# A new order of five engine queues: tile shapes of TensorE put together, a gate series in two halves

## The chip, the cores and the metric

The kernel runs on one core of a Trainium2 chip. The metric is device time in microseconds (us) of one execution, start to end, as the median of several runs. A profile is taken of one execution, with every instruction of each engine: TensorE (PE, its weight loads PEld), VectorE (DVE), ScalarE (ACT), GpSimd (POOL) and SyncE (SP).

## What is computed

The input is 2 sequences of 4096 tokens with 1024 channels, 8192 tokens in all. Cut to what matters:

```python
# attention layer, x: [2, 4096, 1024]
shift = silu(causal_depthwise_conv(x, conv_w, taps=4) + conv_b)
r, k  = split(shift @ in_proj_w.T, 2)                # 64 columns each
u     = sigmoid(x @ ch_gate_w0.T @ ch_gate_w1.T + ch_gate_b1) * x
mg    = shift @ mem_gate_w.T + mem_gate_b
sel, tau = softplus(mg[..., :64]), sigmoid(mg[..., 64:])
g     = -sel * tau
k     = k / max(norm(k), 1e-12) * sel ** tau
S_t   = exp(g_t)[:, None] * S_{t-1} + k_t[:, None] * u_t[None, :]   # over tokens, S: 64 x 1024
o_t   = r_t @ S_t / 8
y     = layernorm(x + o + shift * residual_weight)
# feed-forward layer: per token a cluster, then a tile out of 64, by the signs of layernorm(y)
xn    = layernorm(y) * ln_gamma + ln_beta
tile  = argmax over the best cluster of (sign(xn) @ tile_sigs.T)
xs    = the 16 channels of xn that belong to the tile
u     = (xs - min over the tile's tokens) / (max - min)    # then a spline look-up per channel
out   = layernorm(2 * y + scatter(spline(u) * output_scale[tile]))
```

## The kernel before

The tokens are 32 groups of 256 (`T`), each of two chunks of 128. For a group the kernel transposes the tokens (`fill`, TensorE L483, out by ScalarE `x_out` L829), convolves them (`tap0` on ScalarE L866, three more rounds per block on VectorE, `conv_round` L1211, 12 operations for each half of the channels), and takes the silu (L875). TensorE makes the gate's inner product (`t_blocks` L513) and its outer one (`gate_product` L525 and L526, two halves for each of two chunks), whose tanh (ScalarE L844) VectorE multiplies on the tokens (`gate` L1225). The `projection` (L600) makes r, k and mg from shT, with tiles of 64 columns. VectorE then computes softplus and log-sigmoid of mg by a series: `gates_ratio` (L1263), the square on ScalarE (L953), and `gates_atanh` (L1268 to L1273), five operations on 128 x 256 in which each waits for the one before; `log_tau` and `select` (L1278, L1285) read its two halves.

The recurrence runs in chunks: a scan over the log decays (`sum_decay`, L1304), differences of it on GpSimd (`differences`, L1576 to L1579), their exponentials on ScalarE (`key_scale` L976, `decay_exp` L983, `level_exp` L990), scaled reads and keys on VectorE (`reads_scaled` L1355, `keys_scaled` L1364, `chunk_decay` L1345), the `scores` of six levels on TensorE (L545, L548, tiles of 64 rows), masked by VectorE (`masked`, L1235 and L1237) and put together by GpSimd (`assemble`, L368, seven operations). `out_products` (L562, L564) and `out_reads` (L578, 64 rows) accumulate o into the PSUM tile OB, `states` (L586, 64 columns) and `decay` (L1249) carry the state S on. ScalarE copies OB out (`y_out` L856), GpSimd takes its mean (`mean`, L1616), ScalarE the squares (`squares`, L882), GpSimd the statistics (`statistics`, L1594 to L1603). VectorE makes the normed tokens (`normed` L1371), TensorE turns them (`y_turned` L493), ScalarE takes the signs (`signs` L893), TensorE the keys (`keys`, L500 and L503), VectorE the tile (`best_key` L1378, `choice` L1384 to L1391), GpSimd fetches the 16 channels (`gather`, L1628 and L1631) and works them up (`collect`). SyncE loads a group (L383), stores it (L391, L392) and copies the scaled reads (`spread`, L399).

Each engine runs its own queue in order. The order is written by hand: a function `step(g, p)` per engine calls these operations for different groups, `of(s)` being group g - s, and `pipeline` unrolls a few steps and then runs a loop with two steps in its body, for groups of even and odd number:

```python
lead = (stages + 3) // 2
for g in range(2 * lead):
    step(g, g % 2)
with eng.Fori(lead, looped) as pair:
    step(pair * 2, 0)
    step(pair * 2 + 1, 1)
```

ScalarE's functions lie in two tables; `tables(SILU_AND_TANH)` and `tables(EXP_AND_LOG)` load them (L819), each once per step. What waits for what between engines is a semaphore per result: `wait` and `done` for a result of this group, `earlier` for one of an earlier group. Behind the loop the last groups drain in an order of their own, with the tables of minima and maxima per tile (`extremes`, columns `EXT_ENDS`) on VectorE between them. A second phase then looks up the splines, adds, normalizes and writes the output.

## Time and profile before

| | |
|---|---|
| runs | 1232.28, 1232.66, 1232.77 us; median 1232.66 us |
| profiled execution: span | 1230.0 us |
| busy in the span: PE, DVE, ACT, POOL | 1084.2, 1091.6, 936.7, 840.5 us |
| ACT_TABLE_LOAD (L819) | 66, 1283 ns each |

Times in a row of the trace are from the start of the span. A row of an order of work gives the start, the busy time of the group of instructions, the engine, the line, the operation, the output and inputs by the program's names, their shapes, and how many instructions it holds; in brackets the idle time of that engine ahead of it and what released it. Matmuls are pipelined, so that one begins before the one ahead has ended; the distance between two starts is what an instruction costs there.

### The profile page before, as it was taken

To read this page: it belongs to the slowest core of one execution; us is meant where nothing else is said; L and a number is where in the kernel's file an instruction comes from. 1 tells how busy PE (TensorE), PEld (TensorE's weight loads), DVE (VectorE), ACT (ScalarE), POOL (GpSimd) and SP (SyncE) were. 2 spreads that over 40 slices of the span, in tenths; PEclk is the share of its full clock that TensorE was granted. 3 is DMA by queue.
4 is the path that set the end of the run, shared out by engine and by line. 5 is a ranking of instruction groups with operands and counts; after the bars stand their busy time and mean duration, and the time that the engine had idled before them with its cause. 6 is when DMAs were issued, how large, how long until landed. Compare 5 with 4: busy or idle time off the path is not lost. (4 is left out here: it accounts for less than half of the span.)

```text
span 1230.0 us, 31439 instructions
## 1 busy us (share of the span) xinstructions
PE 1084.2 (88%) x9273; PEld 721.2 (59%) x9278; DVE 1091.6 (89%) x2549; ACT 936.7 (76%) x1804; POOL 840.5 (68%) x1647
## 2 busy tenths in 40 slices
PE   7789999999999999999999999999999997744410
PEld 5556666666666666666666666766666664421000
DVE  5798999999999999999999999999999998988864
ACT  5668888888888888888888888888888875525863
POOL 3236777777777777777777777777777775635675
PEclk9899999999999999999999999999999997766555
DMA  5112223322322223333332232232323222969999
GB/s 150 40 71 96 99 97 110 109 108 108 108 100 96 98 106 108 108 108 108 108 108 108 108 108 108 108 108 108 108 108 108 108 75 75 388 245 353 415 419 383
DMA packets 63651, 174.89 MB, mean 142 GB/s; under 512 B 11435, under 2 KB 22643, under 8 KB 63606
## 3 DMA queue, kind: packets, MB, share of 16 engines
q1 hardware_dynamic: 52118, 149.33, 32.7%
q10 hardware_dynamic: 5984, 23.07, 4.6%
q0 software_dynamic: 5504, 1.94, 1.0%
q8 instruction: 21, 0.34, 0.1%
q14 instruction: 24, 0.20, 0.0%
HBM read 69.06 MB, written 101.04 MB: 138 GB/s over the span
## 5 line engine op out<-in xcount | busy, mean ns | idle before, releaser
L1211 DVE SCALAR_TENSOR_TENSOR acc<-xT_all,cw_sb,acc 128x256 f32<-128x256 f32 x768 | 325.1, 489 | 0.7 <-ACT acc L866 0.7
L368 POOL TENSOR_TENSOR AT<-AT,Wm 128x128 f32<-128x128 f32 x210 | 126.0, 600 | 81.7 <-DVE AT L1237 67.6
L1576 POOL TENSOR_TENSOR X<-bb 128x64 f32<-128x64 f32 x224 | 117.6, 530 | 56.0 <-DVE bb L1304 48.1
L525 PE MATMUL WKB<-w_sb,tS 128*128 128x512 f32 x256 | 139.6, 627 | 8.7 <-ACT tS L836 4.3
L513 PE MATMUL PR<-xT_all,w_sb 128*128 128x256 f32 x512 | 139.1, 395 | 0.2 <-issue 0.2
L866 ACT ACTIVATE acc<-xT_all,cb_sb,cw_sb 128x256 f32<-128x256 f32 x256 | 132.3, 592 | 0.3 <-DVE xT_all L1197 0.3
L600 PEld LDWEIGHTS PR<-shT,w_mg_sb 128*64 128x64 f32 x2048 | 110.9, 137 | 26.9 <-issue 26.9
L600 PE MATMUL PR<-shT,w_mg_sb 128*64 128x128 f32 x2048 | 126.4, 276 | 0.0
L1628 POOL DMA_INDIRECT gsl<-y_ring,gix x64 | 79.8, 1247 | 65.0 <-DVE gix L1391 54.9
L562 PE MATMUL OB<-th_all,AT 128*128 128x512 f32 x256 | 123.9, 606 | 0.0
L893 ACT ACTIVATE sg<-TS,bet,gam 128x256 f16<-128x256 f32 x244 | 122.9, 557 | 0.7 <-PE TS L493 0.6
L600 PE MATMUL PR<-shT,w_rk_sb 128*64 128x128 f32 x2048 | 122.7, 273 | 0.0
L513 PEld LDWEIGHTS PR<-xT_all,w_sb 128*128 128x128 f32 x512 | 88.3, 192 | 56.7 <-issue 49.1
L829 ACT ACTIVATE xT_all<-TS 128x512 f32<-128x512 f32 x128 | 76.2, 596 | 57.8 <-PE TS L483 49.8
L600 PEld LDWEIGHTS PR<-shT,w_rk_sb 128*64 128x64 f32 x2048 | 114.0, 137 | 0.0
L882 ACT ACTIVATE sq<-y_all,nm 128x1024 bf16<-128x1024 f32 x64 | 73.7, 1151 | 50.3 <-POOL nm L1616 48.0
L1219 DVE SCALAR_TENSOR_TENSOR zT_all<-shT,rw_sb,xT_all 128x256 f32<-128x256 f32 x256 | 106.5, 476 | 0.0
L1631 POOL DMA_INDIRECT gbs<-gb_table,gix x64 | 91.0, 1421 | 21.1 <-issue 21.1
L483 PE MATMUL TS<-ident,xin_all 128*128 128x128 f32 x512 | 81.0, 282 | 13.4 <-POOL prior L1544 6.2
L819 ACT ACT_TABLE_LOAD x66 | 84.7, 1283 | 3.4 <-POOL ident L1522 2.3
L1225 DVE SCALAR_TENSOR_TENSOR th_all<-th_all,xin_all 128x1024 f32<-128x1024 f32 x64 | 80.8, 1262 | 0.0
L483 PEld LDWEIGHTS TS<-ident,xin_all 128*128 128x128 f32 x512 | 61.8, 143 | 32.0 <-issue 17.4
(273 smaller groups left out, 2680.6 us busy)
## 6 DMA issues: line engine op xcount, KB each, us to landing
xin_all<-in_x SPq DMA_DIRECT2D x32, 1024.0 KB, 4.9
y_ring<-y_all SPq DMA_DIRECT2D x32, 1024.0 KB, 4.2
y_scratch<-y_all SPq DMA_DIRECT2D x32, 1024.0 KB, 6.4
own<-y_scratch SPq DMA_DIRECT2D x5, 2048.0 KB, 17.7
rows<-y_scratch SPq DMA_DIRECT2D x4, 2048.0 KB, 13.5
out<-rows ACTq DMA_DIRECT2D x8, 1024.0 KB, 18.0
out<-own ACTq DMA_DIRECT2D x6, 1024.0 KB, 19.2
RX<-RE SPq DMA_DIRECT2D x128, 32.2 KB
```

The source lines that it names most:

```text
L368: q.tensor_tensor(late, late, Wm[:, :, l, :].rearrange("p c (n h) -> p c n h", h=h), ALU.add)\
L483: i = pe.transpose(TX[:, (blk % 2) * T + c * P:(blk % 2) * T + (c + 1) * P], xin[b][:, c, blk * P:(blk + 1) * P], ident[:])
L513: i = pe.matmul(PR[:, 0:T], w0_sb[:, blk, :], xT[b][:, blk, HIST:HIST + T], start=(blk == 0), stop=(blk == NB - 1))
L525: pe.matmul(WK[h][:], tS[b][:, chunk_cols(c)], w1_sb[:, half_cols(h)], start=True, stop=False)
L562: pe.matmul(OB[:, half_cols(h)], AT[:, c, :], th[b][c][:, half_cols(h)], start=(c == 0), stop=False)
L600: i = pe.matmul(PR[chunk_rows(c), (at + n) * CH:(at + n + 1) * CH], w[:, blk, n * M:(n + 1) * M], shT[:, blk, chunk_cols(c)], start=(opens ...
L866: nc.scalar.activation(acc[:, blk, :], xT[b][:, blk, 0:T], ACT.Identity, scale=cw_sb[:, blk, 0:1], bias=cb_sb[:, blk:blk + 1]).then_inc(e_ ...
L893: nc.scalar.activation(sg[:, blk, :], at[:, (blk % 2) * T:(blk % 2 + 1) * T], ACT.Sign, scale=gam[:, blk:blk + 1], bias=bet[:, blk:blk + 1 ...
L1211: v.scalar_tensor_tensor(acc[:, blk, :], xT[b][:, blk, i:i + T], cw_sb[:, blk, i:i + 1], acc[:, blk, :], ALU.mult, ALU.add).then_inc(e_con ...
L1219: v.scalar_tensor_tensor(zT[b][:, blk, :], shT[:, blk, :], rw_sb[:, blk:blk + 1], xT[b][:, blk, HIST:HIST + T], ALU.mult, ALU.add).then_in ...
L1576: q.tensor_tensor(x_late, b_late, ref, ALU.subtract)
L1631: q.indirect_dma_start(gbs[b][:, c, :], None, gb_table, bass.IndirectOffsetOnAxis(ap=gix[b][:, 0, c:c + 1], axis=0))\
```

## The change

- TensorE's step has a new order. Before, a step held the scores, then full tiles, states, full tiles, states, full tiles, reads, full tiles, reads, full tiles, half the projection, full tiles, the other half. Now both states stand together, the reads of chunk 1 stand ahead of all four projection calls, and the scores ahead of the reads of chunk 0. For that the scores and the reads of chunk 0 are made a step earlier, the reads of chunk 0 open the accumulation in OB and the products close it (`READ_OPENS`); the gate products of chunk 1 are made a step later.
- `gates_ratio` and `gates_atanh` are split into two halves of 128 columns that alternate: 12 operations on 128 x 128 instead of six on 128 x 256. `log_tau` and `select` wait each for its own half.
- VectorE, ScalarE, GpSimd have a new order too. On VectorE the conv rounds of the next group stand ahead of the scan, `normed` of both chunks stand together behind `keys_scaled`, and `choice` is cut into three calls placed apart. ScalarE's step loads four tables instead of two, begins with `y_out(1)` and `squares(1)` and ends with the silu of its newest group. On GpSimd the mean of chunk 1 and the statistics follow the differences; the gather is a step later.
- `turned`, which gave `y_turned` other PSUM tiles in the last groups, is gone. `EXT_ENDS` has other columns. `pipeline` unrolls three pairs on every engine, and each engine's drain is written out anew (not shown).

```diff
-    EXT_ENDS = (4, 8, 34, 44, 52, 60, 64)
+    EXT_ENDS = (8, 16, 32, 48, 56, 62, 64)
+    READ_OPENS = (True, False)
...
-                    v.tensor_tensor(gw1[:], grw[:], ge[:], ALU.mult).then_inc(e_gw1.sem, 1)
+                    for n in range(2):
+                        v.tensor_tensor(gw1[:, n, :], grw[:, n, :], ge[:, n, :], ALU.mult).then_inc(e_gw1.sem, 1)
...
                     for j in (3, 2, 1):
-                        wait(dve, e_gq, k, 3 - j)
-                        v.scalar_tensor_tensor(grw[:], grw[:], ATANH[j], gl[:], ALU.add, ALU.mult).then_inc(e_gq.sem, 1)
+                        for n in range(2):
+                            wait(dve, e_gq, k, 2 * (3 - j) + n)
+                            v.scalar_tensor_tensor(grw[:, n, :], grw[:, n, :], ATANH[j], gl[:, n, :], ALU.add, ALU.mult)\
+                                .then_inc(e_gq.sem, 1)
```

The new steps, with the group g - s that each call works on in brackets (a call before and after is the same function):

```
TensorE before: scores(3) fill2(1) squares_sum(2) k_turned(3) t0(1) fill3 t1(1) states0(3) t2(1)
  y0(4) states1(3) t3(1) y1(4) products0(3) y2(4) reads0(3) gate0(1) y3(4) gate1(1) reads1(3)
  keys(4) products1(3) fill0(0) gate2(1) projection x2(1) gate3(1) fill1(0) projection x2(1)
TensorE after: gate2(2) fill2(1) gate3(2) t0(1) fill3(1) t1(1) k_turned(3) y0(4) t2(1) squares_sum(2)
  t3(1) y1(4) products0(3) y2(4) states0(3) states1(3) y3(4) products1(3) keys(4) reads1(3)
  projection x4(1) fill0(0) gate0(1) gate1(1) fill1(0) scores(2) reads0(2)
VectorE after: log_tau(2) conv(0; 1,2,3)(1) select_floor step_decay norm_max gate0(2) conv(1; 1,2)(1)
  sum_decay(2) decay0(3) gate1(2) conv(1; 3)(1) decay1(3) log_select log_gate log_scale(2) residual0(1)
  chunk_decay(2) best_key(4) key_norm(2) choice_cluster choice_tile(4) read_key reads_scaled(2)
  choice_row(4) keys_scaled(2) normed0(3) history(0) normed1(3) gates_ratio residual1(1)
  masked0 masked1(2) gates_atanh select(1)
ScalarE after: y_out1 squares1(3) EXP_AND_LOG key_scale decay_exp level_exp(2) gates_in keys_in(1)
  x_out0(0) gates_abs gates_exp reads_in gates_log gates_inverse(1) SILU_AND_TANH tanh0 gates_square
  tanh1(1) x_out1(0) key_squares(1) tap0(0) x_out2(0) tanh2 tanh3(1) x_out3(0) EXP_AND_LOG tau_exp(1)
  signs0(3) tap0(0) signs1(3) keT_out(2) norm_log sel_log(1) y_out0(2) signs2(3) squares0(2) signs3(3)
  t_out(0) SILU_AND_TANH silu0 silu1(0)
GpSimd after: gather(3) assemble(1) collect(3) statistics_kept(2) mean0(1) differences(0) mean1(1)
  statistics(1)
```

The old step of VectorE, for comparison, began with normed1(4), gates_atanh(2), decay0(3), log_tau, select, select_floor, step_decay, sum_decay(2) and only then the conv rounds of (1); that of GpSimd was statistics(2), assemble(1), collect(3), differences(0), mean0(1), statistics_kept(2), gather(2), mean1(1); that of ScalarE had SILU_AND_TANH ahead of its tanh, silu, y_out1 and squares, and EXP_AND_LOG ahead of the rest, with key_scale and level_exp of (1) at its end.

## Rows read from the trace of the kernel before

**Rows 1.** Order of work of VectorE at both ends of the loop.
```profile
38.84 0.42 DVE L1304 TENSOR_TENSOR_SCAN bb<-ones,gn 128x128 f32<-128x128 f32 x1
...
65.59 0.27 DVE L1137 TENSOR_REDUCE sgn<-y_all 128x8 f32<-128x128 f32 x1
...
71.24 0.29 DVE L1268 TENSOR_SCALAR grw<-gl 128x256 f32<-128x256 f32 x1
...
74.99 0.42 DVE L1304 TENSOR_TENSOR_SCAN bb<-ones,gn 128x128 f32<-128x128 f32 x1
...
995.17 0.42 DVE L1304 TENSOR_TENSOR_SCAN bb<-ones,gn 128x128 f32<-128x128 f32 x1
...
1017.22 0.62 DVE L1235 TENSOR_TENSOR Wm<-SC,mask 128x448 f32<-128x448 f32 x1 [1.19 <-PE TS L548]
```

**Rows 2.** Table by windows, one period: busy of PE, PEld, DVE, ACT, POOL; PEclk.
```profile
520.00:551.70 31.70, 31.70 (x282) 21.79 (x281) 29.34 (x68) 26.59 (x55) 23.82 (x47) 1.00 0.29 105
```

**Rows 3.** Order of work of TensorE in that period.
```profile
530.73 1.02 PE L525 MATMUL WKB<-w_sb,tS 128*128 128x512 f32 x2
531.59 0.38 PE L526 MATMUL WKB<-b_split,ones_bf 96*128 96x512 bf16 x1
...
553.91 1.13 PE L578 MATMUL OB<-S,RX 64*128 64x512 f32 x4
554.97 1.12 PE L525 MATMUL WKB<-w_sb,tS 128*128 128x512 f32 x2
555.94 0.38 PE L526 MATMUL WKB<-b_split,ones_bf 96*128 96x512 bf16 x1
```

**Rows 4.** Order of work of ScalarE in that period.
```profile
526.58 1.06 ACT L990 ACTIVATE E<-X 128x1024 f32<-128x1024 f32 x1
527.65 1.28 ACT L819 ACT_TABLE_LOAD   x1
528.95 0.60 ACT L844 ACTIVATE th_all<-WKB 128x512 f32<-128x512 f32 x1
...
536.89 1.15 ACT L882 ACTIVATE sq<-y_all,nm 128x1024 bf16<-128x1024 f32 x1 [1.52 <-POOL nm L1616]
537.95 0.19 ACT L882 ACTIVATION_READ_ACCUMULATOR sq<-y_all,nm 128x1 f32 x1
```

**Rows 5.** Order of work of VectorE in that period, and one row of the drain.
```profile
529.24 3.25 DVE L1211 SCALAR_TENSOR_TENSOR acc<-xT_all,cw_sb,acc 128x256 f32<-128x256 f32 x8
...
535.60 1.21 DVE L1355 TENSOR_TENSOR RE<-E,rr 128x1024 f32<-128x1024 f32 x1
536.74 1.66 DVE L1219 SCALAR_TENSOR_TENSOR zT_all<-shT,rw_sb,xT_all 128x256 f32<-128x256 f32 x4
...
544.74 0.81 DVE L1371 TENSOR_SCALAR yn<-y_all,nm,st 128x1024 f32<-128x1024 f32 x1
...
547.51 1.82 DVE L1271 SCALAR_TENSOR_TENSOR grw<-grw,gl 128x256 f32<-128x256 f32 x3
...
550.51 0.28 DVE L1278 SCALAR_TENSOR_TENSOR xs<-xs,grw 128x128 f32<-128x128 f32 x1
550.71 0.32 DVE L1285 SCALAR_TENSOR_TENSOR sel<-xs,grw 128x128 f32<-128x128 f32 x1
...
1022.48 1.34 DVE L1271 SCALAR_TENSOR_TENSOR grw<-grw,gl 128x256 f32<-128x256 f32 x3
```

**Rows 6.** Order of work of GpSimd in that period.
```profile
520.38 0.88 POOL L1576 TENSOR_TENSOR X<-bb 128x64 f32<-128x64 f32 x2 [0.43 <-DVE bb L1304]
...
526.51 0.37 POOL L1616 TENSOR_TENSOR nm<-ysum,consts 128x1 f32<-128x1 f32 x1
...
530.13 1.33 POOL L1628 DMA_INDIRECT gsl<-y_ring,gix  x1 [1.68 <-DVE gix L1391]
...
538.40 1.18 POOL L1594 TENSOR_TENSOR st<-ssm,consts 128x2 f32<-128x2 f32 x1 [1.54 <-ACT sq L882]
...
544.96 4.68 POOL L368 TENSOR_TENSOR AT<-AT,Wm 128x128 f32<-128x128 f32 x7 [1.65 <-DVE AT L1237]
```

More of the change, by code:

```diff
@@ L346, in own, with pipeline @@
                 return k, k % 2
[L348 to L350 removed]
+            def pipeline(eng, step, lead, looped=NG // 2):
                 for g in range(2 * lead):
@@ L355, in pipeline @@
                     step(pair * 2 + 1, 1)
-                for g in range(2 * looped, ends):
-                    step(g, g % 2)
             def assemble(eng, q, k, b):
@@ L725, in choice_turned @@
+                    if live(g, 2):
+                        after(e_at0[1], g - 3)
+                        scores(*of(2))
+                        after(e_y[1], g - 3)
+                        ends((e_y[0], g - 3),)
+                        out_reads(0, *of(2))
+                pipeline(pe, step, 3)
                 def choice_turned(f):
@@ L1438, in step @@
+                    if live(g, 4):
+                        choice_row(*of(4))
+                    if live(g, 2):
                         keys_scaled(*of(2))
-                        chunk_decay(*of(2))
-                        reads_scaled(*of(2))
+                    if live(g, 3):
+                        normed(0, *of(3))
+                    if live(g, 0):
+                        history(*of(0))
+                    if live(g, 3):
+                        normed(1, *of(3))
                     if live(g, 1):
-                        residual(0, *of(1))
@@ L1443, in step @@
-                        gate(0, *of(1))
+                        gates_ratio(*of(1))
                         residual(1, *of(1))
-                    if live(g, 2) and not last:
+                    if live(g, 2):
                         masked(0, *of(2))
-                    if live(g, 1) and not last:
-                        norm_max(*of(1))
-                    if live(g, 2) and not last:
                         masked(1, *of(2))
-                    if live(g, 3) and not last:
-                        normed(0, *of(3))
@@ L1453, in step @@
-                    if live(g, 1) and not last:
-                        gates_ratio(*of(1))
+                    if live(g, 1):
+                        gates_atanh(*of(1))
+                        select(*of(1))
                     if first(g - 2):
@@ L1457, in step @@
                         spline_tables()
-                pipeline(dve, step, NG + 1, 4)
+                pipeline(dve, step, 3)
+                log_tau(*own(LAST - 1))
+                select_floor(*own(LAST - 1))
+                conv_round(0, 1, *own(LAST))
+                norm_max(*own(LAST - 1))
+                conv_round(0, 2, *own(LAST))
+                step_decay(*own(LAST - 1))
+                conv_round(0, 3, *own(LAST))
+                conv_round(1, 1, *own(LAST))
+                conv_round(1, 2, *own(LAST))
+                log_select(*own(LAST - 1))
+                sum_decay(*own(LAST - 1))
+                log_gate(*own(LAST - 1))
+                log_scale(*own(LAST - 1))
+                conv_round(1, 3, *own(LAST))
+                decay(0, *own(LAST - 2))
+                decay(1, *own(LAST - 2))
+                gate(0, *own(LAST - 1))
+                best_key(*own(LAST - 3))
+                choice_cluster(*own(LAST - 3))
+                residual(0, *own(LAST))
+                residual(1, *own(LAST))
+                choice_tile(*own(LAST - 3))
+                choice_row(*own(LAST - 3))
+                gate(1, *own(LAST - 1))
+                gate(0, *own(LAST))
+                key_norm(*own(LAST - 1))
+                chunk_decay(*own(LAST - 1))
+                reads_scaled(*own(LAST - 1))
+                read_key(*own(LAST - 1))
+                keys_scaled(*own(LAST - 1))
+                normed(0, *own(LAST - 2))
+                normed(1, *own(LAST - 2))
                 masked(0, *own(LAST - 1))
                 masked(1, *own(LAST - 1))
+                gates_ratio(*own(LAST))
                 assemble(dve, v, *own(LAST - 1))
-                norm_max(*own(LAST))
-                gates_ratio(*own(LAST))
                 gates_atanh(*own(LAST))
+                log_tau(*own(LAST))
                 select(*own(LAST))
-                log_tau(*own(LAST))
-                select_floor(*own(LAST))
                 step_decay(*own(LAST))
                 sum_decay(*own(LAST))
-                decay(0, *own(LAST - 1))
-                for c in range(CPG):
-                    normed(c, *own(LAST - 2))
+                select_floor(*own(LAST))
+                norm_max(*own(LAST))
                 log_select(*own(LAST))
```

633 lines of the change are left out of this document (365 added, 268 removed).

## The prediction, made before the result was known

> **What bounds the kernel now.** I read the page first, then a table by windows over one period of the loop, then the order of work of each engine in that period, and last the two ends of the loop. The period is the distance between two scans of VectorE (L1304): from 74.99 for group 1 to 995.17 for group 30 it is 920.2/29 = 31.73 us [rows 1]. In a window of one period TensorE is busy for 31.70 of 31.70 us, VectorE for 29.34, ScalarE for 26.59 and GpSimd for 23.82, at a granted clock of 1.00, which is the level of 2.4 GHz [rows 2]. So TensorE sets the period, at full clock, and the other engines have 2.4, 5.1 and 7.9 us of room. Some 920 of the 1230.0 us of the profiled span are the loop; the lead-in, the drain and the second phase are the rest. The span is 2.7 us short of the median of the runs (1232.66); the sum below is made on the span and the 2.7 are added at the end.
>
> **TensorE loses work.** Each visit to a 64-row or 64-column stretch costs time at both ends. Four reads of the state (L578, 64 rows) take 553.91 to 554.97 = 1.06 us, where a gate product with the same columns takes 530.73 to 531.59 = 0.86; the product right behind the reads takes 554.97 to 555.94 = 0.97 [rows 3]. That is 0.20 + 0.11, and with the instruction ahead of the visit, which gives up to 0.1, 0.3 to 0.4 per visit. The period now holds 13 changes of tile shape, the new order has 7, so three visits go: 3 x 0.35 = 1.06 us. Nothing is added on TensorE, so its own period becomes 31.7 - 1.06 = 30.6.
>
> **The other engines gain work.** ScalarE switches its table four times per group instead of twice: 2 x 1.28 [rows 4], so 26.6 becomes 29.2 of a possible 30.6. The load ends at 528.93 and the next activation starts at 528.95 [rows 4], so I price a switch at 1.29. The Trainium skill ("ScalarE: Activation LUTs", What ACT_TABLE_LOAD costs) gives the same load, 1283 ns, and adds a drain of about 1.4 us to every switch; the row shows 0.02 us after the load, and nothing of the sum goes by that drain.
>
> On VectorE the six operations of the gate series on 256 columns become twelve on 128. Away from GpSimd's series a 256-column operation takes 1.34/3 = 0.45, and a 128-column one starts 0.20 after the last (550.51 to 550.71), so the halves themselves cost nothing: 12 x 0.20 = 2.4 against 6 x 0.45. Beside the seven operations of L368 on GpSimd (4.68 us) the same 256-column operation takes 1.82/3 = 0.61, that is 0.16 more [rows 5, 6]. How a 128-column one fares there no row shows: the bounds are no loss (2.4) and 0.27 per operation of GpSimd (4.3); I take about 0.14 each, nearest to the row, and get 3.4.
>
> **A new ring.** What the order of the queues does is worth more than both. One turn of the following chain is one group, since every link is either a wait for data or the queue order on one engine:
> 1. The scan of group k ends; GpSimd computes the differences, then the mean of chunk 1, which now stands behind them: 520.38 to 526.51 is 6.13 for the first and 0.37 for the second, with 0.07 to start: 6.57 [rows 6].
> 2. ScalarE's step now begins with the squares of chunk 1, which wait for that mean, and the table load, the key scale, the decay and the level exponentials are queued behind it: 1.25 (537.95 + 0.19 - 536.89, with the reading of its sum) + 1.29 + 0.3 + 0.3 + 1.06 [rows 4] = 4.2. The two of 0.3 have 128 columns; I take them for a little over the 0.2 of VectorE's.
> 3. VectorE waits for these exponentials, and so in its order come reads_scaled 1.14, choice_row 0.10, keys_scaled 1.14, normed 0.73, history 0.20, normed 0.73, gates_ratio in halves 0.40, residual 1.58 and both masked 1.47 (0.53 and 0.20 per chunk): 7.5 [rows 5, 1].
> 4. The series in halves, select and log_tau: 3.4, from above.
> 5. The first conv rounds of four blocks, 12 x 0.41 = 4.9, which stood behind the scan before.
> 6. select_floor, step_decay and norm_max 0.67, a gate product 1.18 (the shape of reads_scaled: between its distance and its duration), eight conv rounds 3.2 and the scan 0.42: 5.5 [rows 5, 1]. Of these the norm_max, the gate product and the conv rounds too now stand ahead of the scan.
>
> Sum: 6.57 + 4.2 + 7.5 + 3.4 + 4.9 + 5.5 = 32.1 us. Its ends are 30.3 (no loss beside GpSimd, -1.0, and some ten durations taken at the distance to the next start in place of their end, -0.8) and 33.8 (0.27 in every operation of the series, +0.9, and 0.1 to 0.2 more at each of five hand-overs between engines, +0.8). This is over TensorE's 30.6, so I take **32.1 as the new period**: TensorE would idle 1.5 us per group, at the out_products, which wait for GpSimd's L368 series; VectorE would idle some 3 us ahead of chunk_decay.
>
> **What stands just beside the ring.** The statistics on GpSimd now follow the squares at once and the normed of VectorE wait for them: 538.40 to 543.31 (544.96 less its wait of 1.65) is 4.9 us, against 2.95 of ScalarE and 2.4 of VectorE between the squares and the first normed: hidden by 0.4 us. The gather moves one step later on GpSimd, between choice_row and L368: 530.13 to 536.45 (538.40 less its wait of 1.54 and the mean) is 6.3 us, and from choice_row to the end of the masks it is 6.2; behind the statistics it may end 0.5 to 1 us late [rows 6]. L368 and then the out_products are late by that, which TensorE's 1.5 us of idle time hides; without that cover they would cost up to 1 us per turn. The reads of the state open chunk 0's accumulation a step earlier, the same four matmuls, in TensorE's idle time. The split choice is the same three small operations. SyncE issues in the loop what it issued before, in the same order.
>
> **The ends of the loop.** The first scan stands at 38.84 [rows 1]. Ahead of it come now the conv rounds 4.9, norm_max 0.2, gate 1.18 and conv 3.2, and halves and a table load add 1.6: 49.9. The first turn lacks the squares (1.25), the mean (0.37) and both normed (1.46), since there is no group before; it contains the one-time sign and table work, 65.59 to 71.24 = 5.65 [rows 1], less waits at hand-overs. 32.1 - 3.1 + 5.5 = 34.5, so scan 1 stands at 84.4 against 74.99: **+9.4**. Then 29 turns: 29 x (32.1 - 31.73) = **+10.7**. Behind scan 30 the mask of group 30 starts now at 1017.22, 22.05 later [rows 1]; in the drain's new order the way there is 6.57, then 4.1 on ScalarE (squares, one tanh, the load, the level exponentials), 2.6 for the scaled reads and keys with two small operations, and 2.4 for both normed and the wait for the scores, which shows as 1.19 in the same place now: 15.7, so **-6.3**. The rest of the drain has the same work, with the extremes cut at other columns, two instead of four behind the last choice; I take **+1** for the last series of halves. The second phase is untouched. Together 1230.0 + 9.4 + 10.7 - 6.3 + 1 + 2.7 = **1247 us**.
>
> **Rivals.**
> - *The ring stays under TensorE* (the other side: faster). For it: TensorE is gapless now, and five of the ring's durations are of operations slowed by GpSimd beside them, which could fall elsewhere. Against it: the sum must be 1.45 too long. It decides when the turn falls below 30.6; at 30.6 to 31.2 the loop gains 29 x 0.5 to 1.1, and the same ends give 1204 to 1221. Chance 0.22. Between it and the forecast, at 31.2 to 31.7 per turn, lies 1222 to 1236, chance 0.17.
> - *VectorE and GpSimd hinder each other more.* Twelve small operations, each waiting for one two places ahead, meet seven of L368: at 0.27 each, and the same in the conv rounds, the turn is about 33, and the time 1262 to 1280. For it: the 0.16 per operation that the trace shows. Chance 0.11. The Trainium skill ("SBUF — State Buffer", Who interferes with whom) has a VectorE operation with two SBUF inputs and a GpSimd operation that reads SBUF shut each other out for the whole instruction; strictly that would be 7 x 0.60 = 4.2 in place of 1.0, an estimate of 35.3 per turn, but the 0.16 shows much less.
> - *A table switch costs twice its load.* One of the four loads lies in the ring. Were ScalarE held for 2.6 instead of 1.29, the turn would be 33.4 and the time 1285. Against it: 0.02 us between load and next activation [rows 4]. Chance 0.04.
> - *ScalarE becomes the bound.* If it kept its 5.1 us of stalls beside 29.2 of work the period would be 34.3, the time 1305 or more. Against it: most of its stalls are waits that the new order places elsewhere. Chance 0.03.
>
> **How the numbers follow.** The forecast case is a turn of 31.7 to 32.6, 1236 to 1262, chance 0.43. About 0.2% (2.5 us) is what a measurement of this kernel can tell from no change. Faster by more than that: the first rival's 0.22 and 0.10 of the middle case, 0.32; within it 0.08 (the upper part of the middle case); slower 0.60. The range leaves out the fast end of the first rival and the slow cases beyond 1268, about one in ten on each side: 1211 to 1268.
>
> **What would show it.** Scans 32.1 apart; in the table by windows TensorE busy for about 30.6 of it, its gap ahead of L562 with GpSimd's AT as releaser; VectorE idle about 3 us ahead of L1345 with ScalarE's E as releaser; ScalarE's squares (L882) released by GpSimd's mean; four loads of 1.28 per group; the second scan near 84. It would be wrong if TensorE stays gapless and the scans are below 31, or if the mean is not what releases the squares.

## The result and the profile after

The changed kernel takes 1333.55 us (median of 4 runs, 1327.76 to 1341.99), the kernel before on the same chip 1232.47: a ratio of 1.083 (95% interval 1.078 to 1.087). The direction was forecast, the size was not: 1247, with a range up to 1268.

The page of the profile after, its parts on engines and DMA queues and one group of part 5 (the execution profiled lies at the upper end of the runs, with a span of 1340.3):

```profile
PE 1108.5 (83%) x9278; PEld 756.6 (56%) x9278; DVE 1083.5 (81%) x2741; ACT 1026.2 (77%) x1868; POOL 830.2 (62%) x1647
...
q14 instruction: 84, 0.69, 0.2%
...
L877 ACT ACT_TABLE_LOAD x130 | 166.8, 1283 | 4.6 <-POOL ident L1656 2.3
```

VectorE and GpSimd are no busier than before and TensorE by 24 us, so most of the 110 us more are waiting. Of ScalarE's 90 more, 82 are the 64 table loads that are new, 1.28 each. The second line is easily passed over: a DMA queue that carries instructions moved 84 packets, and 24 in the kernel before.

VectorE's order of work after, at both ends of the loop and in one turn of it (start, busy time, engine, line, operation; in brackets the idle time ahead and its releaser; to be read against [rows 1]):

```profile
49.90 0.42 DVE L1392 TENSOR_TENSOR_SCAN bb<-ones,gn 128x128 f32<-128x128 f32 x1
...
83.86 0.41 DVE L1392 TENSOR_TENSOR_SCAN bb<-ones,gn 128x128 f32<-128x128 f32 x1
...
641.60 0.41 DVE L1392 TENSOR_TENSOR_SCAN bb<-ones,gn 128x128 f32<-128x128 f32 x1
...
651.84 0.15 DVE L1433 COPY RE<-E 128x1 f32<-128x1 f32 x1 [2.97 <-ACT E L1041]
...
662.82 0.55 DVE L1373 SCALAR_TENSOR_TENSOR sel<-xs,grw 128x128 f32<-128x128 f32 x1
668.00 0.29 DVE L1366 SCALAR_TENSOR_TENSOR xs<-xs,grw 128x128 f32<-128x128 f32 x1 [4.64 <-issue]
668.21 4.83 DVE L1293 SCALAR_TENSOR_TENSOR acc<-xT_all,cw_sb,acc 128x256 f32<-128x256 f32 x12
...
677.80 0.42 DVE L1392 TENSOR_TENSOR_SCAN bb<-ones,gn 128x128 f32<-128x128 f32 x1
...
1102.87 0.41 DVE L1392 TENSOR_TENSOR_SCAN bb<-ones,gn 128x128 f32<-128x128 f32 x1
...
1120.48 0.62 DVE L1317 TENSOR_TENSOR Wm<-SC,mask 128x448 f32<-128x448 f32 x1 [0.62 <-PE TS L551]
```

The first two scans are where they were forecast (49.9 and 84.4). The wait of some 3 us for ScalarE's exponentials is there too. But at 663.37 VectorE stops for 4.64 us, released by nothing that the profile shows. This comes back in every second turn, always ahead of `xs` (L1366). `sel` is the last operation of the loop's body on VectorE and `xs` the first of the next pass, so the gap lies where the loop jumps back. The table of windows of the turn without a gap and of the turn with it (busy of PE, PEld, DVE, ACT, POOL; granted clock; DMA share; GB/s; against [rows 2]), and then VectorE's waits from 240 to 1000 us (us in total, times, longest):

```profile
607.70:641.60 33.90, 31.69 (x283) 22.27 (x282) 29.63 (x74) 31.02 (x60) 23.26 (x48) 1.00 0.28 98
641.60:677.80 36.20, 32.26 (x274) 22.70 (x272) 28.21 (x74) 27.62 (x53) 22.69 (x47) 0.91 0.25 93
```

```profile
DVE RE L1433 <- ACT E L1041: 72.0, 21, 3.9
DVE xs L1366 <- issue: 51.9, 11, 5.0
```

TensorE is late by the gap too: ScalarE waits 3.24 us for that `xs`, TensorE for ScalarE's signs, and then it runs some work at a lower clock. Its order of work (against [rows 3]):

```profile
669.60 1.11 PE L496 MATMUL TS<-ident,yn 128*128 128x128 f32 x4 [3.06 <-ACT sg L951]
670.51 3.62 PE L566 MATMUL OB<-th_all,AT 128*128 128x512 f32 x4
...
678.42 1.88 PE L566 MATMUL OB<-th_all,AT 128*128 128x512 f32 x4
```

After 3.06 us without work the same four products take 3.62 us instead of 1.88, and the granted clock of the window is 0.91, between the two levels: part of it ran at 1.2 GHz (0.50 from 670 to 674 us).

ScalarE at the start of its step, in the next turn (against [rows 4]): the squares are released by GpSimd's mean, as forecast, and the activation behind the table load begins 0.02 us after its end.

```profile
685.65 1.15 ACT L940 ACTIVATE sq<-y_all,nm 128x1024 bf16<-128x1024 f32 x1 [0.54 <-POOL nm L1750]
686.71 0.19 ACT L940 ACTIVATION_READ_ACCUMULATOR sq<-y_all,nm 128x1 f32 x1
686.91 1.28 ACT L877 ACT_TABLE_LOAD   x1
688.21 0.40 ACT L1034 ACTIVATE nl<-nl,ln_fix 128x128 f32<-128x128 f32 x1
```

Where the time is, in profiled executions (us; the padded kernel is the first experiment):

| | before | forecast | after | after, padded |
|---|---|---|---|---|
| scan 1 | 74.99 | 84.4 | 83.86 | 84.53 |
| a turn, mean of 29 | 31.73 | 32.1 | 35.14 | 33.00 |
| scan 30 to the end | 234.8 | 229.5 | 237.4 | 235.3 |
| span | 1230.0 | 1244.8 | 1340.3 | 1276.9 |

So almost all of the miss lies in the loop's turn.

### The profile page after: what moved, and what is told of

It reads as the page before. It is cut to its first block and busy times, and to the rows that moved or that the text cites. A ratio compares the mean times of both kernels' runs of the same rounds, so it can differ in the third digit from the quotient of the medians.

```text
span 1340.3 us, 31641 instructions
## 1 busy us (share of the span) xinstructions
PE 1108.5 (83%) x9278; PEld 756.6 (56%) x9278; DVE 1083.5 (81%) x2741; ACT 1026.2 (77%) x1868; POOL 830.2 (62%) x1647
## 5 line engine op out<-in xcount | busy, mean ns | idle before, releaser
L608 PE MATMUL PR<-shT,w_rk_sb 128*64 128x128 f32 x2048 | 139.1, 294 | 20.6 <-ACT shT L933 20.6
L1750 POOL TENSOR_TENSOR nm<-ysum,consts 128x1 f32<-128x1 f32 x62 | 51.3, 828 | 163.0 <-ACT y_all L914 163.0
L608 PEld LDWEIGHTS PR<-shT,w_rk_sb 128*64 128x64 f32 x2048 | 126.5, 149 | 45.1 <-ACT shT L933 33.8
L566 PE MATMUL OB<-th_all,AT 128*128 128x512 f32 x256 | 134.9, 654 | 1.0 <-ACT y_all L914 1.0
L362 POOL TENSOR_TENSOR AT<-AT,Wm 128x128 f32<-128x128 f32 x210 | 110.7, 527 | 33.7 <-DVE AT L1319 19.2
L1710 POOL TENSOR_TENSOR X<-bb 128x64 f32<-128x64 f32 x224 | 83.6, 379 | 71.6 <-DVE bb L1392 70.1
L496 PE MATMUL TS<-ident,yn 128*128 128x128 f32 x512 | 85.5, 292 | 49.2 <-ACT sg L951 48.0
L608 PE MATMUL PR<-shT,w_mg_sb 128*64 128x128 f32 x2048 | 118.4, 274 | 0.0
L496 PEld LDWEIGHTS TS<-ident,yn 128*128 128x128 f32 x512 | 58.9, 146 | 89.4 <-ACT sg L951 85.8
L1712 POOL TENSOR_TENSOR X<-bb 128x64 f32<-128x64 f32 x192 | 104.7, 545 | 0.0
L1762 POOL DMA_INDIRECT gsl<-y_ring,gix x64 | 72.4, 1132 | 44.8 <-issue 28.7
## 6 DMA issues: line engine op xcount, KB each, us to landing
out<-rows ACTq DMA_DIRECT2D x8, 1024.0 KB, 17.7
```

The source lines that it names most:

```text
L362: q.tensor_tensor(late, late, Wm[:, :, l, :].rearrange("p c (n h) -> p c n h", h=h), ALU.add)\
L496: i = pe.transpose(to[:, (blk % 2) * T + c * P:(blk % 2) * T + (c + 1) * P], yn[c][:, blk * P:(blk + 1) * P], ident[:])
L566: pe.matmul(OB[:, half_cols(h)], AT[:, c, :], th[b][c][:, half_cols(h)], start=opens, stop=False)
L608: i = pe.matmul(PR[chunk_rows(c), (at + n) * CH:(at + n + 1) * CH], w[:, blk, n * M:(n + 1) * M], shT[:, blk, chunk_cols(c)], start=(opens ...
L1712: q.tensor_tensor(x_early, ref, b_early, ALU.subtract)
```

## The experiments

**1. Where VectorE's loop lies among its instructions.** In the turn with the gap the trace has instruction transfers of 8192 bytes on VectorE's queue at 658.79, 663.81, 666.19 and 668.67; between 240 and 960 us there are 54 of them, and one in the kernel before. In the compiled program an instruction has 64 bytes, so that a transfer brings 128. The loop's body has 277 instructions after the change (272 before), waits and counters included, and begins on the last instruction of a block of 128: it touches four blocks. Before, it begins at the 92nd of a block and touches three. The theory: a loop over three blocks stays loaded, one over four is fetched anew in each pass. Its rival: the gap is a wait of the new order that the profile doesn't name. Two kernels, neither of which changes the loop: the changed one with four stores of one element ahead of VectorE's queue (the loop then begins at the fourth instruction of a block, three blocks), and the kernel before with 34 of them (the loop begins at the 126th, four blocks).

```diff
+                for n in range(4):       # after_pad4; range(34) in before_pad34
+                    v.memset(spare[:, n:n + 1], 0.0)
                 v.memset(S[0][:], 0.0).then_inc(s_cv, 1)
```

> The changed kernel with four one-element memsets of a tile that nobody reads, put ahead of VectorE's queue where it waits for its first loads anyway (14 us). Theory 1 (instruction fetch): in the changed kernel VectorE's loop begins on the last instruction of a block of 128 instructions (8192 bytes), covers four such blocks, and has them fetched again in every pass (five instruction transfers per two groups, 4.6 us of idle time ahead of L1366). Four instructions more move its begin into the next block, it covers three, and the transfers and the 4.6 us go: no instruction transfer on that queue in the loop, scans about 33.3 us apart as in the first turns of the changed kernel (32.4, 33.2, 33.4) in place of 35.1, time 1333 - 29 x 1.8 = about 1280 us. Theory 2 (a wait of log_tau that the profile does not name): four instructions far ahead change nothing, 1333 us plus or minus 6, and the 4.6 us stay.

> The kernel before with 34 such memsets, which move the begin of its VectorE loop to the last three instructions of a block, so that its 272 instructions cover four blocks instead of three. Theory 1: the kernel before gets what the changed one has, five instruction transfers per pass and a gap of some 4.6 us on VectorE once per two groups; VectorE has 2.4 us of room per group there, but TensorE has none, so between 0 and 2.3 us per group, I expect about 1: 1262 us (1235 to 1300). Theory 2: 1232 us, no gap and no transfers in the loop.

Measured: after_pad4 1279.18 us, ratio to before 1.038 (1.036 to 1.040); before_pad34 1263.12, ratio 1.025 (1.023 to 1.026). Four stores save 54.4 us, 34 cost the old kernel 30.8. Windows of two turns of after_pad4, then VectorE's waits in before_pad34 from 240 to 960 us and its page's line on instruction transfers:

```profile
614.14:646.88 32.74, 31.41 (x281) 22.12 (x280) 29.39 (x75) 29.34 (x57) 22.77 (x47) 1.00 0.28 102
646.88:680.04 33.16, 31.09 (x281) 22.15 (x280) 29.62 (x74) 29.32 (x57) 23.34 (x47) 1.00 0.28 100
```

```profile
DVE yn L1374 <- issue: 22.2, 11, 2.1
DVE grw L1271 <- issue: 14.1, 11, 1.3
```

```profile
q14 instruction: 85, 0.69, 0.2%
```

In after_pad4 the gap is gone, TensorE's clock is 1.00 in both turns, and one instruction transfer is left between 240 and 960 us. These two turns are 65.90 where they were 70.10. (Passes differ: over the 29 turns the two profiles lie 62 us apart, where the medians of the kernels lie 54.4 apart.) In before_pad34 the gaps appear in a kernel whose order is the old one. The theory stands, the rival falls. The Trainium skill ("Runtime: NRT & Kernel Launch", Instruction fetch mechanics) has most engines hold two blocks of 16 KiB, and a taken branch to an instruction outside them wait for a transfer. That the jump back costs a transfer agrees with the traces. The transfers of this queue are half that size: a loop over three of them stayed loaded and one over four, 32 KiB in all, did not. No run tells whether four would stay if they lay otherwise.

**2. What is left without the transfers: the gate series.** after_pad4 still turns in 33.00 instead of 32.1. One suspect was the series in halves: back to 256 columns in the new order (after_pad40_whole, 40 stores, three blocks), and halves alone in the old order (before_halves, 20 stores, three blocks).

```diff
-                    for n in range(2):
-                        v.tensor_scalar(grw[:, n, :], gl[:, n, :], ATANH[4], None, ALU.mult).then_inc(e_gq.sem, 1)
+                    v.tensor_scalar(grw[:], gl[:], ATANH[4], None, ALU.mult).then_inc(e_gq.sem, 1)
...
```

> The changed kernel with the gate series on 256 columns again (six operations, as before the change) and 40 memsets, so that its VectorE loop of 271 instructions begins early in a block. Theory 1 expects no instruction transfers in the loop here either. What is compared is after_pad4: if the halves cost nothing as the prediction had it (2.4 to 3.4 against 6 x 0.45 to 0.61), the two agree within 8 us; if each of the twelve small operations costs 0.1 us more than half of a large one (rival: a fixed cost per operation), this one is 29 x 1.2 = 35 us faster; if the alternation of halves hides the latency between dependent operations, it is up to 29 x 1 us slower.

> The kernel before with the gate series in two halves and nothing else of the change, and 20 memsets so that its loop of 287 instructions on VectorE covers three blocks. VectorE has 2.4 us of room per group there: the prediction's view (halves cost nothing away from GpSimd, about 1 us beside it, off the path of the kernel before) expects 1232 us within 3; rival (each small operation costs 0.1 us more, and the wait between VectorE and GpSimd reaches TensorE): up to 1.2 us per group, 1265 us.

Measured: after_pad40_whole 1275.03, ratio 1.034 (1.032 to 1.035), turn 32.81; before_halves 1240.43, ratio 1.004 (1.003 to 1.006), turn 32.01. The halves cost some 4 us in the new order and 4.6 in the old one (the kernel before took 1235.87 beside before_halves, on the same chip): a loss, but not the 29 x 0.9 = 26 that are looked for.

**3. What is left: GpSimd beside VectorE.** Summed row by row, a turn of after_pad4 has the forecast's steps 1, 2 and 6 within 0.3 us and step 3 0.4 longer; the largest difference lies in the conv rounds. VectorE there, and GpSimd beside it (two views of after_pad4; against [rows 5, 6]):

```profile
633.20 0.35 DVE L1355 TENSOR_SCALAR grw<-gl 128x128 f32<-128x128 f32 x2
...
635.35 0.55 DVE L1376 SCALAR_TENSOR_TENSOR sel<-xs,grw 128x128 f32<-128x128 f32 x1
635.82 0.28 DVE L1369 SCALAR_TENSOR_TENSOR xs<-xs,grw 128x128 f32<-128x128 f32 x1
636.02 6.09 DVE L1296 SCALAR_TENSOR_TENSOR acc<-xT_all,cw_sb,acc 128x256 f32<-128x256 f32 x12
642.03 0.21 DVE L1382 TENSOR_SCALAR gl<-sel 128x128 f32<-128x128 f32 x1
```

```profile
634.20 0.98 POOL L1768 DMA_INDIRECT gbs<-gb_table,gix  x1 [0.30 <-issue]
635.20 4.21 POOL L363 TENSOR_TENSOR AT<-AT,Wm 128x128 f32<-128x128 f32 x7
```

The twelve conv rounds take 6.01 us, forecast 4.9. GpSimd's seven additions start only when the gather is issued, 1.9 us after the masks (633.28), so they lie beside the conv rounds rather than beside the series. In the next turn they start 0.7 us after the masks (666.24) and lie beside the series (VectorE, then GpSimd):

```profile
666.17 0.35 DVE L1355 TENSOR_SCALAR grw<-gl 128x128 f32<-128x128 f32 x2
...
669.80 5.48 DVE L1296 SCALAR_TENSOR_TENSOR acc<-xT_all,cw_sb,acc 128x256 f32<-128x256 f32 x12
675.20 0.21 DVE L1382 TENSOR_SCALAR gl<-sel 128x128 f32<-128x128 f32 x1
```

```profile
666.95 4.43 POOL L363 TENSOR_TENSOR AT<-AT,Wm 128x128 f32<-128x128 f32 x7
```

Series and conv rounds take 642.03 - 633.20 = 8.83 us in the first turn and 675.20 - 666.17 = 9.03 in the second. So the time of the gather decides where the additions are paid for, and hardly how much. To try whether it is the additions, short_assemble is after_pad4 with these additions cut to 8 of 64 columns of a chunk, waits and order kept:

```diff
-                    q.tensor_tensor(late, late, Wm[:, :, l, :].rearrange("p c (n h) -> p c n h", h=h), ALU.add)\
+                    n, m = max(cut // (2 * h), 1), min(cut // 2, h)
+                    add = Wm[:, :, l, :].rearrange("p c (n h) -> p c n h", h=h)
+                    q.tensor_tensor(late[:, :, 0:n, 0:m], late[:, :, 0:n, 0:m], add[:, :, 0:n, 0:m], ALU.add)\
```

> Leaves out part of the computation: in the loop each of GpSimd's seven additions of assemble touches 8 of the 64 columns of a chunk, so that it is short; waits, counts and the order of all queues stay. If the conv rounds of the forecast's step 5 are long only because GpSimd's additions run beside them, the twelve rounds fall from 5.4 to 6.0 to about 4.9, and the three operations ahead of them, the end of the series and the two that read its halves, from 2.8 to 3.6 to about 2.5: the turn falls from 33.0 to some 31.9, and the time from 1279 to 1248. If those steps are long for another reason, the turn stays at 32.6 or more and the time above 1268.

Measured: 1237.65, ratio 1.005 (1.003 to 1.007), turn 31.46: the turn fell by 1.54, more than the 1.1 expected. The same stretch of VectorE in short_assemble, in a turn of the second kind (the additions start 0.7 us after the masks), then in one of the first, and a window of a turn:

```profile
637.85 0.35 DVE L1357 TENSOR_SCALAR grw<-gl 128x128 f32<-128x128 f32 x2
...
640.04 0.30 DVE L1371 SCALAR_TENSOR_TENSOR xs<-xs,grw 128x128 f32<-128x128 f32 x1
640.27 4.90 DVE L1298 SCALAR_TENSOR_TENSOR acc<-xT_all,cw_sb,acc 128x256 f32<-128x256 f32 x12
645.09 0.21 DVE L1384 TENSOR_SCALAR gl<-sel 128x128 f32<-128x128 f32 x1
```

```profile
606.37 0.36 DVE L1357 TENSOR_SCALAR grw<-gl 128x128 f32<-128x128 f32 x2
...
613.70 0.21 DVE L1384 TENSOR_SCALAR gl<-sel 128x128 f32<-128x128 f32 x1
```

```profile
618.54:649.93 31.39, 31.23 (x284) 22.39 (x282) 27.85 (x74) 29.50 (x57) 21.48 (x47) 1.00 0.29 106
```

Series and conv rounds take 645.09 - 637.85 = 7.24 us against 9.03 with the full additions, and 613.70 - 606.37 = 7.33 against 8.83. So what was cut from GpSimd's seven additions costs VectorE 1.8 us in the one kind of turn and 1.5 in the other. The additions themselves take 4.43 and 4.21 us whole and 2.62 and 2.66 cut, so they are shorter by as much; the 2.6 us that are left cost the conv rounds next to nothing (4.81 in short_assemble). The changed kernel itself bears this out: in its turn with the gap the additions run in the gap (662.65 to 666.4), and the conv rounds that follow take 668.21 to 672.96, 4.75 us. The additions also end earlier for TensorE in short_assemble, which is busy for 31.23 of 31.39; the differences between the stretches of VectorE don't depend on that.

**4. Taking work off the ring.** Gate products and the table load stand on the ring; these kernels move them, one at a time and together (all on three blocks). gate0 puts the gate product of chunk 0 from ahead of the second conv rounds to behind residual0; gate0b puts it behind decay0 and, on ScalarE, moves y_out of chunk 1 between the two silu calls; gate1 moves the product of chunk 1 behind residual0 and loads each group in two chunks. The suffix load puts the table load ahead of the squares and both normed behind residual1, drain stands for the exchange of experiment 5, whole for the series of 256 columns; gate1_load and gate1_load_whole have that exchange too.

```diff
                         norm_max(*of(2))
-                        gate(0, *of(2))
...
+                        gate(0, *of(2))          # gate0: ahead of chunk_decay; gate0b: behind decay0
                         chunk_decay(*of(2))
...
+                    tables(EXP_AND_LOG)          # ..._load
                     if live(g, 3):
                         squares(1, *of(3))
-                    tables(EXP_AND_LOG)
```

> The changed kernel with eight memsets as in after_pad4, and one call of VectorE moved: the gate product of the first chunk (1.14 us) from ahead of the scan to behind residual 0, where VectorE sits idle for 3 us in every group. Ring theory: the period of 32.96 us that is left without the instruction transfers is the ring of the prediction (scan, differences, mean, squares, exponentials, scaled reads and keys, series, conv rounds, scan), so 1.14 us off the ring comes off every turn: 31.8 us, 1279 - 29 x 1.14 = 1246 us. Rival (the period is set by ScalarE, busy 29.8 us with four table loads, or by TensorE's order): 1279 us, and the idle time only moves.

> As gate0, and on ScalarE the table load goes ahead of the squares of chunk 1, into the 0.8 us in which they wait for the mean, instead of behind them; on VectorE gates_ratio and residual 1 go ahead of both normed, so that these do not wait for the statistics. Ring theory: 0.8 us of the 1.28 of the load are hidden, so the turn falls to about 31.0 (TensorE's own 30.6 to 31.3 may be the floor): 1246 - 29 x 0.8 = 1223 us, under the kernel before. If a table load costs ScalarE about 1.4 us more than its row, wherever it stands, the gain is the same 0.8 or more. Rival as in gate0: no change, 1279.

> As gate0_load, and in GpSimd's drain the differences of the last group go ahead of collect of the fourth last, which waits 4.3 us for a gather's transfer while the scan of the last group is already there (scan at 1065.9, differences from 1071.3 on in after_pad4; VectorE then waits 5.0 us at reads_scaled). Theory: 5 us off the drain: 1218 us. Rival (the drain is bound by the minima and maxima on VectorE, which only move forward): no change against gate0_load.

> gate0 once more without what it made late: there the load of the next group on SyncE waited for the moved gate product and TensorE's fill for the load. Now the gate product of chunk 0 stands right behind decay 0 (1 us behind the scan), so that the load goes out 1 us later than in after_pad4 and not 6; and since the last conv rounds end 1.1 us later, ScalarE copies OB (y_out of chunk 1) between its two silu calls instead of behind them, so that the mean and the squares are as early as before. Ring theory: 1.14 us off every turn, 31.8 us, 1279 - 33 = 1246 us. Rival (the period is set by ScalarE's four loads or by TensorE): 1279 us.

> gate0b with ScalarE's load of the exponentials ahead of the squares of chunk 1, in the time in which they wait for the mean, and with gates_ratio and residual 1 ahead of both normed on VectorE. Ring theory: up to 1.28 us of the load leave the ring, 0.8 at least: turn 30.6 to 31.0, 1213 to 1223 us, faster than the kernel before. Rival: another chain (the gather and L368 on GpSimd behind the statistics, then TensorE up to the next scores) takes over at 31.5 to 33, 1240 to 1280 us.

> The changed kernel with eight memsets as in after_pad4 and the gate product of chunk 1 moved from 1 us behind the scan, where GpSimd is in its differences, to behind residual 0, where GpSimd has nothing to do with VectorE; the load of a group is cut into its two chunks, so that the first goes out early and only half of it waits for the moved product. Theory (ring, and a gate product holds up one operation of the differences for its whole length, as gate0b showed: 1.34 us there became 2.49): that operation falls from 1.34 to some 0.3, the differences from 6.1 to 5.0 us, and the turn by the same 1.1: 31.8 us, 1279 - 32 = 1247 us. Rival 1 (the ring is not what sets the period): 1279 us. Rival 2 (the fill waits for the second half of the load): 1260 to 1300, with a wait of TensorE for a transfer in the trace.

> gate1, and with it the load of the exponentials ahead of the squares, gates_ratio and residual 1 ahead of both normed (as in gate0b_load, 0.6 to 0.8 us per turn), and the exchanged drain (4.4 us). Ring theory: turn 31.0 to 31.2, 1279 - 29 x 1.9 - 4.4 = about 1220 us, faster than the kernel before. Rival (the gather and L368 behind the statistics, and TensorE's chain behind them, take over): 1235 to 1250.

> gate1_load with the gate series on 256 columns again. after_pad40_whole was 4 us faster than after_pad4 and before_halves 4.6 us slower than the kernel before, so 4 us less than gate1_load: about 1216 us; rival (no difference now that L368 lies beside the conv rounds): equal within 2 us.

| kernel | us | ratio to before (95%) | turn |
|---|---|---|---|
| gate0 | 1335.78 | 1.082 (1.079 to 1.085) | 34.85 |
| gate0_load | 1365.46 | 1.106 (1.104 to 1.108) | 35.83 |
| gate0_load_drain | 1364.21 | 1.104 (1.101 to 1.106) | 35.97 |
| gate0b | 1279.20 | 1.037 (1.035 to 1.038) | 32.95 |
| gate0b_load | 1261.53 | 1.023 (1.021 to 1.024) | 32.37 |
| gate1 | 1289.55 | 1.046 (1.042 to 1.050) | 33.24 |
| gate1_load | 1299.34 | 1.053 (1.052 to 1.055) | 33.80 |
| gate1_load_whole | 1292.72 | 1.048 (1.046 to 1.050) | 33.50 |

gate0, gate1 and the four built on them are slower than was expected of them. One reason is common to all six, and is the largest of TensorE's waits in each: a gate product also frees the input buffer, and SyncE's next load waits for both. In gate0 the load goes out 8.6 us behind the scan instead of 2.4, and TensorE's transposes wait for it. With the table load moved as well, VectorE waits for ScalarE's gates besides (`gw` for `grw`, 64.1 us from 240 to 960 in gate1_load). TensorE's waits in gate0, then in gate1, from 240 to 960 us:

```profile
PE TS L487 <- DMA xin_all<-in_x: 47.0, 20, 2.5
```

```profile
PE TS L488 <- DMA xin_all<-in_x: 16.3, 17, 1.5
```

gate0b was free of that and gained nothing. Why, shows GpSimd's differences, the first step of the ring. In after_pad4 the third of them runs beside one gate product, in gate0b beside two, in gate1 beside none (one line of each kernel):

```profile
615.14 1.34 POOL L1715 TENSOR_TENSOR X<-bb 128x64 f32<-128x64 f32 x1
```

```profile
644.29 2.49 POOL L1716 TENSOR_TENSOR X<-bb 128x64 f32<-128x64 f32 x1
```

```profile
623.28 0.60 POOL L1715 TENSOR_TENSOR X<-bb 128x64 f32<-128x64 f32 x1
```

The operation ends when the gate products have ended; the second product adds 2.49 - 1.34 = 1.15 us, which is its length (615.12 to 616.25, 1.13). What the move took off VectorE's steps came back in GpSimd's. The Trainium skill ("SBUF — State Buffer", Who interferes with whom) has a VectorE operation with two SBUF inputs hold the shared port for the whole instruction, and a GpSimd operation that reads SBUF wait until its end; these lines agree with it to 0.02 us. In the other direction the measured cost is smaller: GpSimd's additions take 4.2 to 4.4 us, and VectorE loses 1.5 to 1.8 by them.

gate0b_load is the one gain: the table load off the ring, with both normed moved, gives 17.7 us. The exponentials end 1.4 us earlier behind the scan (10.5 against 12.0 in gate0b, means of the loop's turns), but the turn falls by only 0.58: VectorE now waits 0.9 us per turn for ScalarE's gates (`gw` for `grw`, 19.3 us in 22 waits from 240 to 960).

**5. The drain.** The forecast took 5.3 us off behind scan 30, and 0.5 came on. In the drain of after_pad4 GpSimd has collect of group 28 ahead of the differences of 31, and waits there for the gather:

```profile
1069.73 0.21 POOL L1783 COPY last_all<-gix 128x2 uint32<-128x2 uint32 x1 [4.26 <-DMA gbs<-gb_table,gix]
...
1071.28 0.54 POOL L1713 TENSOR_TENSOR X<-bb 128x64 f32<-128x64 f32 x2
```

```diff
-                collect(*own(LAST - 3))
                 differences(*own(LAST))
+                collect(*own(LAST - 3))
```

> after_pad4 with one exchange in GpSimd's drain: differences of the last group ahead of collect of the fourth last, which waits there 4.3 us for a gather's transfer. Theory: reads_scaled of the last group starts 5 us earlier and what hangs on it too, 1274 us. Rival (the end is set by minima and maxima on VectorE and by the last choice, which are not later for it): 1279 us.

Measured: 1274.76, ratio 1.034 (1.032 to 1.037): 4.4 us less than after_pad4, as was expected. But the exchange is not shown to be worth that much. Of the 4.9 us between the two profiled spans only 1.6 lie behind scan 30 (233.7 against 235.3); the rest lies ahead of it, where the two kernels are the same, half of it already at scan 0 (48.75 against 50.52). The same exchange took 1.25 us off gate0_load. Another part of the term is the way to the mask of group 30, 17.15 us in after_pad4 (forecast 15.7), 1.14 of it a wait of normed for the statistics.

**6. TensorE's order alone.** before_proj is the kernel before with all four projection calls together and nothing else moved.

```diff
                         projection(w_rk_sb, 0, 0, *of(1))
+                        projection(w_mg_sb, 2, 1, *of(1))
+                        projection(w_rk_sb, 0, 1, *of(1), closes=True)
...
-                        projection(w_mg_sb, 2, 1, *of(1))
-                        projection(w_rk_sb, 0, 1, *of(1), closes=True)
```

> The kernel before with one part of the new order of TensorE alone: the two halves of the projection stand together, ahead of the fourth gate product and the second fill, so that one visit to the 64-column tiles goes (two changes of tile shape of 13). The prediction's price is 0.3 to 0.4 us per visit, and TensorE is gapless there: 30 x 0.35 = 10 us, 1222 us. Rival (ScalarE waits for the gate product and the fill that are 3.6 us later now, and its later gates reach VectorE, which has 2.4 us of room): 1232 us or more.

Measured: 1309.24, ratio 1.061 (1.059 to 1.062), turn 34.10. The expected gain did not come: ScalarE waits for the transposes, `xT_all` from L483, 85.0 us from 240 to 960. The fewer visits of TensorE gain nothing where the tiles between them were what fed another engine in time.

**7. The repairs together.** after_best is gate0b_load with the drain of experiment 5 and the series in whole.

> The three edits that helped one by one, together and with the loop of VectorE on three blocks: the gate product and the table load off the ring (1261.5 by itself), the differences of group 31 ahead of collect (4.4 us by itself) and the series in whole (4 to 6.6 us by itself). If these add up the time is 1251 to 1253, with a turn of about 32.0; the kernel before at 1232 stays the faster one. If TensorE's waits for GpSimd's AT, which came with the first edit, have become the limit, the whole series gives nothing and the time is 1257.

Measured: 1256.37, ratio 1.020 (1.018 to 1.021), turn 32.35. They don't add up: behind scan 30 the profile is 6.7 us shorter than that of gate0b_load, but the turn is no shorter. One line of TensorE's waits and one window of after_best:

```profile
PE OB L567 <- POOL AT L363: 22.7, 22, 1.5
```

```profile
600.77:633.15 32.38, 30.85 (x281) 21.90 (x280) 29.34 (x68) 29.29 (x57) 25.11 (x47) 1.00 0.29 103
```

TensorE now waits 1.03 us per turn for the additions, ScalarE 0.56 for TensorE's projection (`xs`), and VectorE 0.95 for ScalarE's gates. A ring through TensorE may now be as long as VectorE's; no run shows that. No kernel tried beats the one before.

## Why the prediction was wrong

**The step that failed is the period.** It was put at 32.1 and is 35.14 in the profile of after. Two things were wrong in it.

1. *Instruction transfers, absent from the prediction.* It summed the operations of VectorE and never asked where the loop's instructions lie. Four blocks instead of three cost 54.4 of the 101 us (shown by padding alone, in both kernels). The cost is not just the gap: TensorE loses its clock behind it.
2. *"Beside the seven operations of L368 ... I take about 0.14 each".* This term, 1.0 us for GpSimd's hindrance, was too small. The base was right: without it the series and the conv rounds come to 2.4 + 4.9 = 7.3, and short_assemble measures 7.24 and 7.33. With the full additions they are 1.5 us longer in one kind of turn and 1.8 in the other. Its place was wrong too: all of it was put on the series, and in every second turn most of it falls on the conv rounds, as the gather holds the additions back by 1.9 us (0.7 in the other turns), where "0.5 to 1" was written. That delay itself, which TensorE's idle time was to hide, hardly changes the sum.

What is left after the padding is 0.9 per turn over the forecast (32.94 in the middle of the loop, 32.07 by the sum). Of this 0.63 is hindrance beyond the 1.0. Another 0.45 are two hand-overs that the sum put at nothing, though its range allowed for some: 0.26 from the end of the exponentials to reads_scaled and 0.19 in which normed waits for the statistics, which were to be "hidden by 0.4". The last step is 0.25 shorter than forecast. The time of after_pad4, 1279, is that of the rival *VectorE and GpSimd hinder each other more* (1262 to 1280), which had 0.11; the hindrance is 0.21 to 0.26 per addition.

**The drain term, -6.3 + 1, was mis-sized**: +0.5. It took the way of group 30 for the whole. Counted from scan 30, the mask of group 30 came 4.9 us earlier than before, that of group 31 only 0.6; collect's wait for the gather ahead of the last differences was overlooked, and without it (after_drain) the second is 2.8. What takes up the rest behind it was not taken apart.

**What was right.** The lead-in: scan 0 at 49.90, scan 1 at 83.86 and 84.53 (49.9 and 84.4). That scan 0 is met to the digit is luck: after_pad4 and after_drain, whose lead-in is the same, have it at 50.52 and 48.75. Steps 1 and 2 of the ring: from the scan's end to the end of the level exponentials 614.55 to 625.29 = 10.74 in after_pad4, forecast 6.57 + 4.2 = 10.77. That it is this ring which bounds the turn: VectorE waits 3 us for ScalarE's E, the squares wait for the mean. Taking the table load out of the ring shortened the turn by 0.58, the smaller additions by 1.54.

**What did not show.** TensorE was to be busy for 30.6 of a turn and to stand idle at the out_products, waiting for GpSimd's additions. In after_pad4 it is busy for 31.41 and 31.09 (31.70 before), and its waits are for `key_u`, for ScalarE's signs and for the copied reads (13.0, 11.3 and 6.9 us from 240 to 960). The busy time fell by 0.45, not by the 1.06 that three visits were priced at.

**The rivals.** *The ring stays under TensorE* fell: no full kernel of the new order had a mean turn under 32. *A table switch costs twice its load* fell: in the rows shown the next activation starts 0.02 us after the load. *ScalarE becomes the bound* fell: 29.3 of 32.7 busy in after_pad4. The 35.3 per turn that the prediction worked out for strict exclusion is near the 35.14 of after by chance: after_pad4 has the same additions and turns in 33.00. What makes the time slower than before even in short_assemble is the lead-in, +8.5, and the end, +1.5, which its faster turns (29 x -0.27 = -7.9) don't pay back.

**Still open** is why before_halves loses 4.6 us; no run took its parts apart. gate1's turns vary from 32.3 to 35, and no run settles why. Nor is it shown which chain sets the turn of after_best.

## What to carry to other kernels

Look at the queue of instruction transfers on the profile's page before and after an edit of a loop, and if its packets grow, try a few instructions of padding ahead of the loop before blaming the order: here four were worth 4% of the time, and 34 cost the old kernel 2.5%. Price work that moves by what will run beside it, VectorE's with two SBUF inputs and GpSimd's above all; a delay of the one only shifted what it cost the other. Put every hand-over between engines into the sum. When a product is moved, ask what its end releases besides its result, such as an input buffer and the load behind it.

## What the runs showed that I had not expected

A loop of 272 or 277 instructions on VectorE ran without transfers where it lay on three blocks of 128, and with some five transfers of 8192 bytes per pass on four; the stall was 4.64 us in one place after the change, and 1.9 to 2.1 and 1.3 us in two places in before_pad34. GpSimd's operation of 64 columns took 0.60, 1.34 and 2.49 us beside none, one and two gate products of VectorE. Behind 3.06 us of idle time TensorE's four products took 3.62 us in place of 1.88.
